# A block stack of splat and wavelet convolution: statistics moved behind a first last tap, one queue for the subbands, a Gelu between image 2's halves, and the last group's bias set in its bank

**Trace summary.** The page is one execution under the profiler, slowest core; times in us unless marked ns, Lnnn a source line. Parts: engine busy times, 40 slices in busy tenths (PEclk is TensorE's granted clock), DMA queues, the critical chain, the costliest instruction groups (busy, mean ns, idle before and its releaser), DMA issues.

```text
span 233.5 us, 3447 instructions
## 1 busy us (share of the span) xinstructions
PE 199.6 (85%) x1329; PEld 127.2 (54%) x1329; DVE 187.7 (80%) x233; ACT 121.0 (52%) x231; POOL 123.5 (53%) x82
## 2 busy tenths in 40 slices
PE   0104888889999999999899995999996999999991
PEld 0003676558878988878544452444553445544450
DVE  1797988897299966999999999399999997625384
ACT  2436997620887639312599832772248422632231
POOL 0667999950910054000039994519996099993000
PEclk9999999999999999999999998899999999999999
DMA  7999600000006080000000599996522888249767
GB/s 186 229 245 215 141 3 0 0 3 11 4 8 206 8 192 8 0 0 3 0 1 3 79 218 248 215 222 128 121 51 52 203 152 152 51 104 211 190 182 177
DMA packets 12036, 24.62 MB, mean 105 GB/s; under 512 B 5602, under 2 KB 6644, under 8 KB 10996
## 3 DMA queue, kind: packets, MB, share of 16 engines
q1 hardware_dynamic: 8612, 19.18, 36.6%
q10 hardware_dynamic: 3408, 5.22, 9.8%
HBM read 6.11 MB, written 4.72 MB: 46 GB/s over the span
## 4 chain that ended last, share of the span: by engine, by line
PE 51%; DVE 25%; POOL 8%; ACT 8%; DMA 4%; SPq 2%; issue 1%; ACTq 0%; DVEq 0%
PE psum L949 25%; PE psum L1018 20%; DVE psum L1180 18%; POOL kt L545 7%; DMA x_sb<-in_x_dram 4%; PE psum L914 3%; ACT kt L774 2%; DVE xt_u L1203 2%; ACT psum L746 2%; SPq L435 1%; DVE small L1056 1%; DVE x_sb L1101 1%; ACT kt L673 1%; ACT xh_t L690 1%; PE psum L975 1%
## 5 line engine op out<-in xcount | busy, mean ns | idle before, releaser
L1018 PE MATMUL psum<-xt_u,cv_t 128*128 128x480 f16 (+1 forms) x540 | 106.3, 360 | 5.8 <-ACT xt_u L757 3.9
L1018 PEld LDWEIGHTS psum<-xt_u,cv_t 128*128 128x128 f16 x540 | 53.0, 99 | 58.5 <-issue 5.4
L949 PE MATMUL psum<-kt,xt_u 128*128 128x280 f16 (+14 forms) x648 | 76.2, 274 | 3.3 <-POOL kt L545 3.1
L949 PEld LDWEIGHTS psum<-kt,xt_u 128*128 128x128 f16 x648 | 59.0, 99 | 18.4 <-POOL kt L545 3.5
L1180 DVE SCALAR_TENSOR_TENSOR psum<-xh_t,dwc,psum 128x768 f32<-128x768 f32 (+1 forms) x36 | 64.7, 1820 | 4.4 <-ACT psum L746 3.7
L774 ACT ACTIVATE kt<-psum,small 128x10 f32<-128x10 f32 (+7 forms) x84 | 30.2, 447 | 41.2 <-PE psum L1018 40.5
L701 ACT ACTIVATE r_sb<-psum,small 128x480 f32<-128x480 f32 (+1 forms) x20 | 12.0, 636 | 27.4 <-PE psum L949 27.4
L1180 DVE SCALAR_TENSOR_TENSOR acc<-xh_t,dwc,acc 128x768 f32<-128x768 f32 (+1 forms) x12 | 21.7, 1838 | 3.2 <-ACT acc L746 2.9
L381 POOL TENSOR_TENSOR r_sb<-x_sb 128x1152 f32<-128x1152 f32 x2 | 5.3, 2637 | 30.4 <-DVE x_sb L1101 30.4
L593 POOL TENSOR_TENSOR hp<-kt 128x1152 f32<-128x1152 f32 x3 | 9.1, 3021 | 14.0 <-DMA kt<-kt 13.9
L914 PE MATMUL psum<-cst,xh_t 128*128 128x128 f32 x72 | 12.6, 301 | 4.3 <-DVE xh_t L1296 2.8
(11 more groups left out here) (133 smaller groups left out, 213.1 us busy)
## 6 DMA issues: line engine op xcount, KB each, us to landing
ht<-hp SPq DMA_DIRECT2D x15, 288.0 KB, 5.5
kt<-kt ACTq DMA_DIRECT2D x12, 288.0 KB, 5.0
r_sb<-x_sb SPq DMA_DIRECT2D x12, 288.0 KB, 6.9
out_dram<-r_sb SPq DMA_DIRECT2D x12, 288.0 KB, 4.5
x_sb<-in_x_dram SPq DMA_DIRECT2D x4, 576.0 KB, 13.9
x_sb<-in_x_dram SPq DMA_DIRECT2D x4, 288.0 KB, 6.0
x_sb<-in_x_dram SPq DMA_DIRECT2D x4, 192.0 KB, 7.7
cvw<-in_L_conv_cv_w_dram SPq DMA_DIRECT2D x1, 576.0 KB, 16.4
```

What stands on the lines that cost most here:

```text
L949: last = pe.matmul(o[:, lo - r0:hi - r0, c0:c1], xt[:, xs, t % 2, n, :], src[:, lo - ROWS[a][0]:hi - ROWS[a][0], :], start=(first and (xs, ...
L1018: last = pe.matmul(o[:, h0 - r0:h1 - r0, c0:c1], cv_t[:, ws, t, :], u[:, b % 2, us, h0 + dr:h1 + dr, c0 + dc:c1 + dc], start=(t == TAP_ORD ...
```

**Starting point.**

- median of 3 runs: 235.65 us
- the profiled execution: 235.25 us
- its span, first to last instruction: 233.5 us
- TensorE matmuls busy: 199.6 us (85%)
- VectorE busy: 187.7 us (80%)
- GpSimd busy: 123.5 us (53%)
- ScalarE busy: 121.0 us (52%)
- mean granted clock of TensorE: 0.992

**Computes.**

```python
x = x + _L0_conv_ref(_gn(x), sigma_x, sigma_y, opacity)
x = x + _L1_conv_ref(_gn(x), dw_w, dw_b, pw_w, pw_b, cv_w, cv_b)
```

```python
ll, ch, cv, cd = _haar_dwt(x)                          # 4 subbands of 48x48
t = stack(transposed subbands)                         # 128 channels
t = _conv2d(t, dw_w, dw_b, groups=C4, pad=1)           # depthwise 3x3
t = _conv2d(t, pw_w, pw_b, groups=1, pad=0)            # 1x1
t = _conv2d(t, cv_w, cv_b, groups=1, pad=1)            # full 3x3
t = jax.nn.gelu(t, approximate=False)
out = _haar_idwt(transposed quarters of t)
```

**Patch.** Seven edits.

1. `image_moments(1)` goes from behind tap 6 of image 1 to behind the first part of its last tap, in `finish_depth(1)`.
2. SyncE issues all DMAs of `subbands`. ScalarE's one, with its two waits, is gone.
3. The whole right half of image 2 is normalised by GpSimd. ScalarE's half, its wait and `tpad_upper` are gone.
4. The Gelu of image 1's last group goes from behind `tap0(3)` to between the second and the third part of `depth_hi(2)`.
5. GpSimd's multiplication in `result` gets a second operation, an addition of a zero that a memset writes once.
6. VectorE makes `gfull`, the bias in the scale of the bank, once behind `gbias`.
7. Between `last_sums(2)` and `last_sums(3)` VectorE waits for the Gelu of group 17 and writes `gfull` in six pieces into the bank of group 19, the last. TensorE waits for that before group 19 and accumulates onto it. The group's Gelu is then one instruction without a bias.

```diff
-                    for n in range(1 if (t, b) == ACT_MOVES else 2):
+                    for n in range(2):
                         subbands_move(sp, b, t, n)
...
                     pool.wait_ge(ht_right[b], 32)
-                    out_, in_, scale, bias = norm_subbands(b, 1, HALF if b == 2 else 0)
+                    out_, in_, scale, bias = norm_subbands(b, 1)
...
+                if b == 0:
+                    pool.memset(zero, 0.0)
                 link(columns_back(pool, b))
-                link(pool.tensor_scalar(k2, k2, mhalf, None, ALU.mult))
+                link(pool.tensor_scalar(k2, k2, mhalf, zero, ALU.mult, ALU.add))
...
-                if b == 2:
-                    act.wait_ge(tpad_upper, 1)
...
+                    if n == NG * B - 1:
+                        act.activation(dst, src, ACT.Gelu, scale=cscale).then_inc(gelu_done, 1)
+                        continue
...
             gelu_back(0, range(3, NG - 1))
-            act.wait_ge(cols_done[ACT_MOVES[0]], 1)
-            act.wait_ge(tpad_right, 1)
-            subbands_move(act, ACT_MOVES[1], ACT_MOVES[0], 1)
             depth_hi(1)
             gelu_back(0, range(NG - 1, NG))
-            normalise_subbands(2)
             tap0(2)
             gelu_back(1, range(NG - 1))
-            depth_hi(2)
+            depth_hi(2, range(PARTS - 1))
+            gelu_back(1, range(NG - 1, NG))
+            depth_hi(2, range(PARTS - 1, PARTS))
             tap0(3)
-            gelu_back(1, range(NG - 1, NG))
...
-                    if n >= 2:
+                    preset = n == NG * B - 1
+                    if preset:
+                        pe.wait_ge(bias_set, 1)
+                    elif n >= 2:
                         pe.wait_ge(gelu_done, n - 1)
...
+                dve.wait_ge(gbias_done, 1)
+                dve.tensor_scalar(gfull, gbias, r2, WS * DS, ALU.mult, ALU.mult)
+
+            def last_bias():
+
+                n = NG * B - 1
+                r0, r1 = GROUPS[NG - 1]
+                dve.wait_ge(gelu_done, n - 1)
+                bank = bank_out[n % 2][:, 0:(r1 - r0) * PATCH].rearrange("p (h w) -> p h w", w=PATCH)
+                for rows in PLACES[1], PLACES[2]:
+                    h0, h1 = max(rows[0], r0) - r0, min(rows[1], r1) - r0
+                    for w, (w0, w1) in enumerate(PLACES):
+                        place = 3 * PLACES.index(rows) + w
+                        ins = dve.tensor_copy(bank[:, h0:h1, w0:w1], gfull[:, place:place + 1].unsqueeze(2)
+                                              .to_broadcast([P, h1 - h0, w1 - w0]))
+                ins.then_inc(bias_set, 1)
...
-                    if (b, t) == (1, 6):
-                        image_moments(1)
...
                         last_tap(b, g)
+                    if (b, g) == (1, 0):
+                        image_moments(1)
...
-            for b in range(POOL_RESULTS, B):
-                last_sums(b)
+            last_sums(B - 2)
+            last_bias()
+            last_sums(B - 1)
```

More of the change, by code:

```diff
@@ L162, in splat_wavelet_kernel @@
         (gauss, inv2, opn, bn1, mv1, gn1, mom, spread, rmom, gn2, sd, so, ro, s2, r2,
-         rsd, cscale, omax, omx, romx, espl, first_sum, first_negm, gbias) = view(
-            [3 * CH, 2 * CH, CH, 72, 4, 16, PAIRS * MOM, PB * P, PB * MOM, 12 * PAIRS] + 13 * [1] + [9])
+         rsd, cscale, omax, omx, romx, espl, first_sum, first_negm, zero, gbias, gfull) = view(
+            [3 * CH, 2 * CH, CH, 72, 4, 16, PAIRS * MOM, PB * P, PB * MOM, 12 * PAIRS] + 14 * [1] + [9, 9])
         STATS = SP // 6
@@ L263, in splat_wavelet_kernel @@
         var2, scale2, tpad_zero = sem("var2"), sem("scale2"), sem("tpad_zero")
-        tpad_left, tpad_right, tpad_upper = sem("tpad_left"), sem("tpad_right"), sem("tpad_upper")
+        tpad_left, tpad_right = sem("tpad_left"), sem("tpad_right")
         tap0_done, dw_done = sem("tap0_done"), sem("dw_done")
@@ L270, in splat_wavelet_kernel @@
         edge_row, edge_ready = sem("edge_row"), sem("edge_ready")
-        all_done, gbias_done = sem("all_done"), sem("gbias_done")
+        all_done, gbias_done, bias_set = sem("all_done"), sem("gbias_done"), sem("bias_set")
         u_hi_done, u_lo_done = sem("u_hi_done"), sem("u_lo_done")
@@ L309, in splat_wavelet_kernel @@
         POOL_RESULTS = 2
-        ACT_MOVES = (3, 2)
         LOWER_TURN = NJ * HALF // RB // 4
@@ L362, in subbands_move, with norm_subbands @@
                             hp_tile(t)[p0:p0 + 32, :]).then_inc((ht_left, ht_right)[t % 2][b], 16)
-        def norm_subbands(b, t, h0=0, h1=PATCH):
-            return (tpad[:, b % 2, 1 + h0:h1 + 1, 1 + HALF * t:1 + HALF * (t + 1)],
-                    ht[:, b % 2, SUB * t:SUB * (t + 1)].rearrange("p (h w) -> p h w", w=HALF)[:, h0:h1],
+        def norm_subbands(b, t):
+            return (tpad[:, b % 2, 1:PATCH + 1, 1 + HALF * t:1 + HALF * (t + 1)],
+                    ht[:, b % 2, SUB * t:SUB * (t + 1)].rearrange("p (h w) -> p h w", w=HALF),
                     *(gn2[:, 12 * (b // PB) + 2 * n + b % PB:12 * (b // PB) + 2 * n + b % PB + 1] for n in (3, 4)))
@@ L603, in result @@
                     pool.wait_ge(tpad_right, B)
-                    pool.wait_ge(tpad_upper, 1)
                 else:
                     pool.wait_ge(res_done, b)
+                if b == 0:
+                    pool.memset(zero, 0.0)
                 link(columns_back(pool, b))
-                link(pool.tensor_scalar(k2, k2, mhalf, None, ALU.mult))
+                link(pool.tensor_scalar(k2, k2, mhalf, zero, ALU.mult, ALU.add))
                 pool.wait_ge(x1_in[b], 64)
@@ L724, in normalise_subbands @@
                     act.wait_ge(tr_done, TILES * TB)
-                if b == 2:
[L726 to L729, removed]
+                out_, in_, scale, bias = norm_subbands(b, 1)
+                act.activation(out_, in_, ACT.Identity, scale=scale, bias=bias).then_inc(tpad_right, 1)
             def tap0(b):
@@ L747, in tap0, with depth_hi @@
                                    bias=dwc[:, TAPS:TAPS + 1]).then_inc(tap0_done, 1)
-            def depth_hi(b):
+            def depth_hi(b, parts=range(PARTS)):
                 if b == 0:
@@ L754, in depth_hi @@
                     act.wait_ge(cv_done, NG * (b - 1))
-                for g in range(PARTS):
+                for g in parts:
                     act.wait_ge(dw_done, PARTS * b + g + 1)
@@ L1019, in convolve @@
                                              u[:, b % 2, us, h0 + dr:h1 + dr, c0 + dc:c1 + dc],
-                                             start=(t == TAP_ORDER[0] and ws == 0 and us == 0),
+                                             start=(t == TAP_ORDER[0] and ws == 0 and us == 0 and not preset),
                                              stop=(t == TAP_ORDER[-1] and us == 1), skip_group_check=True)
```

**After the run.** The kernel now needs 2.3% less time.

The changed kernel takes 229.84 us as the median of 4 runs (229.68 to 230.83), against 235.69 us for the kernel before beside it. The ratio is 0.9766, with a 95% interval of 0.9748 to 0.9784: 5.85 us faster. The profiled execution took 229.68 us with a span of 227.9, so it fell by 5.57 us; before it was 235.25 and 233.5.

A forecast was written before the change was run, and what follows sets the result against it. The end was taken to follow tap 0 of image 2. Tap 0 earlier 2.87, Gelu stall 1.90 and tail 0.13, less 0.1, gave 4.8 us: 235.65 to 230.85, say 230.9, range 229.8 to 232.9.

The forecast's parts named there:

- The two large terms: Tap 0 of image 2 starting 2.87 us earlier, and the 1.90 us Gelu stall behind image 2's group 0 going.
- The equation: End of convs is tap 0 of image 2's start plus 21.87, two convs 52.2 and Gelu stall 1.90; then the tail.
- Moments: Image 1's statistics on VectorE, moved past GpSimd's column sums, cost 1.04 us instead of 3.31, so 2.27 goes.
- Tap 0: Image 2's tap 0 on ScalarE starts at 147.7, 2.87 us earlier, with ScalarE free at 147.5.
- The moved load: Image 2's right-half load, second in SyncE's queue, lands at 146.0, and GpSimd's half ends at 147.5.
- The Gelu: Image 1's last-group Gelu, among image 2's parts, ends at 172.3, before needed at 175.1; the 1.90 us stall goes.
- The thin margins: Image 3's first part, ready at 26.9 against 26.96 wanted, just fits; 0.1 us set, bounds 0 and 0.5.
- The last group: One Gelu instead of six pieces gains 0.13 us in the tail; setting the bank costs nothing, at most 1.8.
- GpSimd's multiplication: L608 on GpSimd, 6.14 us, saves some 3.5 for each of two images, but not on the path.
- the slow clock in the new gap: Rival: clock falls in the 1.8 us gap ahead of image 2, costing 1.7, time 232.5; chance 0.10.
- The late load: Rival: the moved load lands between 146.5 and 149, time 231.5 to 235, chance 0.10; slower than before, chance 0.05.
- The late bank: Rival: the last group's bank is set late, costing up to 1.8 us, time up to 232.6; chance 0.06.

The follow-up runs named there:

- experiment 1: Changed kernel with the statistics of images 2 and 3 put back behind tap 6 of image 1: 233.16 us.
- experiment 4: Kernel before, with only the statistics moved from behind tap 6 to behind the first part of image 1's last tap: 233.75 us, ratio 0.9916.
- experiment 6: Changed kernel, ScalarE again issuing one load of image 2's right half and normalising half of its rows: 230.99 us.
- experiment 7: Changed kernel, ScalarE again issuing one load of image 2's right half, GpSimd still normalising all of it: 230.84 us.
- experiment 11: Changed kernel with image 0's last activation DMA issued later, GpSimd's right half split with upper 18 rows first, and `gfull` made in `last_bias`: 229.01 us, ratio 0.9708.
- experiment 10: Changed kernel with two ScalarE copies, 1.3 us together, ahead of the f16 write of image 2's first part, widening TensorE's gap: 234.32 us.
- experiment 2: Changed kernel with the statistics back behind tap 6, mean difference and its sum kept in PSUM so none has two SBUF inputs: 232.77 us.
- experiment 3: Changed kernel with the statistics back behind tap 6, PSUM operands as in experiment 2, the last small instruction also reading PSUM: 230.02 us.
- experiment 5: Changed kernel with the Gelu of image 1's last group back behind tap 0 of image 3: 233.15 us.
- experiment 8: Changed kernel without the bias set in the last group's bank, with six Gelu pieces and no extra instruction behind the bias: 229.78 us.
- experiment 9: Changed kernel with GpSimd's multiplication in the results of images 0 and 1 back to one operation: 229.81 us.

**Why the prediction came out as it did.**

The forecast was 230.9 and 4.8 us of gain; measured were 229.84 and 5.85, and 5.57 between the profiled executions. The two large terms, the earlier tap 0 and the Gelu stall, came as forecast. What is left of 0.8 us is small terms that all fell on the same side, and it brought the time to 0.04 above the lower end of the range. Four make it up between the profiled executions: 0.27 ahead of the change, 0.26 at tap 0, 0.16 in two convs and 0.1 ahead of image 3.

- **What bounds the kernel.** The equation held to the hundredth: tap 0's start to image 2's conv is 169.04 - 147.17 = 21.87 in the changed kernel, as before. Experiments 1, 4, 6, 7 and 11 moved tap 0 by +2.3, -2.3, +1.05, +0.6 and -0.9, and the convs ended later or earlier by as much. In experiment 1 TensorE's own late conv, with the slow clock, added half a us. The equation ends with the convs. Its premise of a tail that stays held here (6.82), but not in experiments 4 and 10 (8.1).
- **Moments.** 1.04 us was forecast and 1.02 measured. Experiments 1 to 3 show the cause. The forecast put the whole difference on the squaring. 1.87 of the 2.27 is there, and 0.4 is the instruction ahead of it, which met GpSimd's earlier sum (0.57 instead of 0.16, experiment 1). The last one, with one input, waits too when it is the one that meets GpSimd.
- **Tap 0.** It was at 147.17 instead of 147.7. Half of this is the 0.27 by which all of this execution was early, and the other half, 0.26, is ScalarE's own steps ahead of tap 0: aligned with the kernel before, it came free at 147.26 where I had 147.5.
- **The moved load.** Its time was mis-sized: I took 146.0 from the load in that place before, and it landed at 145.4, aligned 145.7. But it didn't set tap 0. Even landing at 146.0 it lets GpSimd be done at 147.35, not at the 147.5 that I wrote, and so before ScalarE. The load that I priced it by had shared the DMA engines with ScalarE's, issued 0.6 us before it, and this one is gone. With ScalarE's load back the one in second place took 6.2 and 6.3 (experiments 7 and 6), against 6.0 before and 5.3 in the changed kernel. The prediction gave 145.6 by the queue rule of "DMA: Bandwidth & Descriptors" in the Trainium skill, section "Queues, rings and completion order", and took the row instead. The trace fits the rule better, with its 145.4, or 145.7 aligned.
- **The Gelu.** 1.90 was forecast; the stall is gone, and experiment 5 brings back 1.90.
- **The thin margins.** I had set 0.1 us ahead of image 3 and it was 0, as VectorE began image 3's taps 5.86 behind part 1 and not 6.1 to 6.2. Two convs took 52.04 instead of 52.2.
- **The last group.** 0.13 forecast, about 0.1 in the tail, and experiment 8 shows that the instruction behind `gbias` (0.26, forecast 0.2) takes it back. The bank was set at 214.57, where the forecast had 216.
- **GpSimd's multiplication.** 2.27 us instead of 6.14, and nothing at the end.
- **The rest.** 0.27 us came from ahead of the change: the matmuls behind the moment matmuls began at 135.16 instead of 135.43. It is within what one profile differs from another at the kernel's start.

The parts, each from its undoing, aligned: edit 1 2.84, edit 4 2.06, edits 2 and 3 1.07 (edit 2 alone 0.60), edits 6 and 7 -0.2, edit 5 0.0. Their sum is 5.8, the whole, aligned too, 5.2 (5.48 less the 0.27). The half us of difference is TensorE's late conv with the slow clock, which comes only where edit 1 is undone.

Of the rivals, the slow clock in the new gap didn't come with 1.70 us; experiment 10 shows that its price was right (1.7) and that 1.3 us more of gap would have brought it in most runs. The late load went the other way; left on ScalarE's queue it would have been late enough to cost 0.6 us (experiment 7). The late bank has 2.1 us of margin (214.57 against about 216.7, when the last group starts) and 0.8 in experiment 9.

**What to carry to other kernels.**

Find the one start that the end follows, here tap 0 of an image, and price each edit by what it moves there; a shorter step elsewhere (1.3 us of Gelu at the very end, 3.9 us twice on GpSimd) can be worth nothing. Then look at the tail as well: here it grew by over 1 us where the last load of activations was issued behind the result stores instead of ahead of them. Look at small VectorE instructions that take microseconds: if they end with a GpSimd instruction, move them out of its time or give them PSUM inputs. Price a load that changes queue with what else will be under way then, not with the load that had its place before. And where a wait is put down to another engine, check that engine's end against the DMA issues in front of the waiting instruction.

**What the runs showed of the hardware that was not expected.**

- A VectorE instruction on two elements per partition, with one input and both ends in SBUF, lasted 1.91 us, until GpSimd's ended; with its input in PSUM it took 0.16 (experiments 2 and 3). The Trainium skill, page "SBUF — State Buffer", section "Who interferes with whom", says that a VectorE instruction with two SBUF inputs contends with a GpSimd one that reads SBUF. It also says that `tensor_scalar` can enter modes that take both port pairs, and that of the two engines the one that comes second is then blocked for the whole instruction. The runs agree with both, down to two elements.
- The same load landed 0.9 us earlier, aligned, out of SyncE's queue, issued 0.7 later and behind another, than out of ScalarE's (experiment 7). In the kernel before and in experiment 4 ScalarE's was as early as SyncE's.
- The last load of activations, 144 KB, took 2.8 us issued 1.1 ahead of SyncE's four result stores, and 5.1 issued 0.24 and 0.35 behind the first of them (the changed kernel, and experiments 4 and 10). That the stores are the reason is argued.
- The idle time of TensorE that follows from a late tap 0 splits in two, a part at a Gelu inside image 1 (0.69, 0.90 and 0.43) and a constant 1.70 ahead of image 2 (experiments 4, 6 and 7). The clock stayed up, where it had fallen behind single gaps of 2.51 and 2.62 us.
- GpSimd's multiplication of 2304 elements takes 6.13 us with one operation and 2.27 with a second one added (experiment 9 and the changed kernel).
